# Two transformer blocks: score and maximum products on half of TensorE's rows, maxima reduced two heads wide, loops written out

### Which function is being tuned?

```python
scores = jnp.einsum('bhtd,bhsd->bhts', q, k) / scale
causal = jnp.tril(jnp.ones((t, t), dtype=bool))
scores = jnp.where(causal, scores, -jnp.inf)
probs = jax.nn.softmax(scores, axis=-1)
attn = jnp.einsum('bhts,bhsd->bhtd', probs, v)
```

### What does the change do?

Score and maximum products read only the 64-partition half that holds their head: the partition slice picks the half, and the zero rows of the keys fall away. A maximum block holds both heads of one or two pairs, each head in a bank of its own, and is reduced by one instruction over both banks; there are two such buffers (four banks) where there were three of one bank. The mask is added by four products of 64 rows (two halves of the rows, two heads). The transposed maxima go to the next score bank instead of MT; a list of all fills of the score banks gives the counts to wait for. Within a step the maximum blocks stand in two places instead of four. The loops over quads are written out on all engines.

```diff
+BUFS = 2
 
 
 
 def blocks_of(c):
-    full = [(i, j, 1, k, CH) for k in range(c) for i in range(TPC) for j in range(4)]
-    return full + [(i, j, n, c, (i + 1) * P) for i, n in ((0, 4), (1, 2), (2, 1), (3, 1)) for j in range(0, 4, n)]
+    return full + [(i, a, n, c, (i + 1) * P) for i, n in ((0, 2), (1, 2), (2, 1), (3, 1)) for a in range(0, 2, n)]
...
-    cost = [n * width + P // 2 for _, _, _, n, _, width in BLOCKS]
+    cost = [2 * n * width + P for _, _, _, n, _, width in BLOCKS]
...
+def fills():
+
+    out = []
+    for L in range(2):
+        out.append((L, 0, "rows", 0))
+        for g in range(QUADS):
+            for u in range(NSTEP):
+                rows_at = START_ROWS_AT if g == 0 and u < CUT else ROWS_AT
+                out += [(L, g, u, 0), (L, g, u, 1)]
+                if u in rows_at and g + rows_at[u][0] < QUADS:
+                    out.append((L, g + rows_at[u][0], "rows", rows_at[u][1]))
+                out += [(L, g, u, 2), (L, g, u, 3)]
+    return out
+
+
+FILLS = fills()
+FILL = {name: n for n, name in enumerate(FILLS)}
+FILLED = [len(FILLS) // 2, len(FILLS)]
...
+        halves = sb("halves", [P, 2, 2 * P])
+        tri = sb("tri", [P, 2, 2 * P], BF16)
+        pick = [tri[:, 0, 0:P], tri[:, 1, 0:P]]
+        mask = [tri[:, 0, P:], tri[:, 1, P + P // 2:]]
         Qn = sb("Qn", [P, 2, 3 * CH], BF16)
-        Kn = sb("Kn", [P, 2, 2, 3 * CH], BF16)
+        Kn = sb("Kn", [P, 2, 3 * CH], BF16)
...
+        Kr = sb("Kr", [P, 2, T], BF16)
...
         ST = psum("ST", [P, RING, 512])
-        MX = psum("MX", [P, RING, 512])
+        MX = psum("MX", [P, 2 * BUFS, 512])
         OT = psum("OT", [P, 512])
-        MT = psum("MT", [P, 512])
...
             def max_block(L, g, b):
 
                 n = NMAX * (QUADS * L + g) + b
-                c, i, j0, heads, k, width = BLOCKS[b]
+                c, i, a0, pairs, k, width = BLOCKS[b]
                 Q, at = q_src(c)
                 K = Kr if c == NC - 1 else Kn
                 if b == 0 or BLOCKS[b - 1][0] != c:
...
                         pe.wait_ge(s_n[c], 64 * (QUADS * L + g + 1))
                 if c == NC - 1 and BLOCKS[b - 1][4] != k or b == MAX_END[2]:
                     pe.wait_ge(s_kr[k], 32 * (QUADS * L + g + 1))
-                if not (L == 0 and isinstance(g, int) and g == 0 and b < RING):
-                    pe.wait_ge(s_red, n - 2 if b >= RING - 1 else n - 1)
-                for h in range(heads):
-                    j = j0 + h
-                    dst = MX[:, b % RING, h * width:(h + 1) * width]
-                    mm = pe.matmul(dst, Q[:, j // 2, at + i * P:at + (i + 1) * P],
-                                   K[:, j // 2, j % 2, k * CH:k * CH + width], start=True, stop=k < c)
+                if n >= BUFS:
+                    pe.wait_ge(s_red, n - BUFS + 1)
+                for p in range(pairs):
+                    a = a0 + p
+                    dst = [MX[:, 2 * (n % BUFS) + h, p * width:(p + 1) * width] for h in range(2)]
+                    for h in range(2):
+                        rows = slice(ROWS * h, ROWS * h + MROW)
+                        mm = pe.matmul(dst[h], Q[rows, a, at + i * P:at + (i + 1) * P],
+                                       K[rows, a, k * CH:k * CH + width], start=True, stop=k < c)
                     if k == c:
-                        mm = pe.matmul(dst[:, i * P:(i + 1) * P], ident16[:, :], mask_ts[:, :], start=False, stop=True)
+                        for part, n0 in enumerate((0, P // 2)):
+                            for h in range(2):
+                                rows = slice(ROWS * h, ROWS * (h + 1))
+                                mm = pe.matmul(dst[h][:, i * P + n0:(i + 1) * P], pick[part][rows, :],
+                                               mask[part][rows, :], start=False, stop=part == 1)
                 mm.then_inc(s_max, 1)
 
             def max_rows(L, g, c):
                 n = NC * (QUADS * L + g) + c
+                fill = FILL[L, g, "rows", c]
                 pe.wait_ge(s_nmax, n + 1)
-                pe.wait_ge(s_mrow, n)
+                if fill >= RING:
+                    pe.wait_ge(s_exp, fill - RING + 1)
                 for i in range(TPC):
-                    mm = pe.matmul(MT[0:12, i * P:(i + 1) * P],
+                    mm = pe.matmul(ST[0:12, fill % RING, i * P:(i + 1) * P],
                                    nmax[:, c % 2, 4 * i:4 * i + 4, :].rearrange("p j k -> p (j k)"), ident16[:, :],
                                    start=True, stop=True)
-                mm.then_inc(s_mtp, 1)
+                mm.then_inc(s_st, 1)
 
             def scores(L, g, u, j):
                 G = QUADS * L + g
-                idx = 4 * (NSTEP * G + u) + j
+                fill = FILL[L, g, u, j]
                 c, tiles = STEPS[u]
                 Q, at = q_src(c)
                 K = Kr if c == NC - 1 else Kn
                 if u == STEP0[c] and j == 0:
                     pe.wait_ge(s_mq[c % 2], 64 * (2 * G + c // 2 + 1))
-                if not (L == 0 and isinstance(g, int) and g == 0 and 4 * u + j < RING):
-                    pe.wait_ge(s_exp, idx - 2)
-                bank = ST[:, (4 * u + j) % RING, :]
+                if fill >= RING:
+                    pe.wait_ge(s_exp, fill - RING + 1)
+                bank = ST[:, fill % RING, :]
+                p0 = ROWS * (j % 2)
                 for tile, t0, col in tiles:
-                    mm = pe.matmul(bank[:, col:col + CH - t0], K[:, j // 2, j % 2, tile * P:(tile + 1) * P],
-                                   Q[:, j // 2, at + t0:at + CH], start=True, stop=True)
+                    mm = pe.matmul(bank[:, col:col + CH - t0], K[p0:p0 + MROW + 3, j // 2, tile * P:(tile + 1) * P],
+                                   Q[p0:p0 + MROW + 3, j // 2, at + t0:at + CH], start=True, stop=True)
                 mm.then_inc(s_st, 1)
 
...
                 def max_blocks(part):
 
                     if more or not ahead:
-                        for b in range(first + count * part // 4, first + count * (part + 1) // 4):
+                        for b in range(first + (count * part + 1) // 2, first + (count * (part + 1) + 1) // 2):
                             max_block(L, g + ahead, b)
 
                 scores(L, g, u, 0)
                 max_blocks(0)
                 scores(L, g, u, 1)
-                max_blocks(1)
                 if u >= LAG:
                     sums(L, g, u - LAG, new)
                 elif not new:
                     sums(L, g - 1, NSTEP + u - LAG, False)
-                max_blocks(2)
                 if u in rows_at and (more or not rows_at[u][0]):
                     max_rows(L, g + rows_at[u][0], rows_at[u][1])
                 scores(L, g, u, 2)
-                max_blocks(3)
+                max_blocks(1)
                 if not more and u >= OUT_STEP:
                     out_stages(L, u - OUT_STEP, EARLY)
                 scores(L, g, u, 3)
...
-                with pe.Fori(0, QUADS - 1) as g:
+                for g in range(QUADS - 1):
...
             def keep_rows(L, g, c):
-                n = NC * (QUADS * L + g) + c
-                act.wait_ge(s_mtp, n + 1)
-                act.activation(mrow[:, c % 2, :], MT[0:12, :], ACT.Copy).then_inc(s_mrow, 1)
+                fill = FILL[L, g, "rows", c]
+                act.wait_ge(s_st, fill + 1)
+                act.activation(mrow[:, c % 2, :], ST[0:12, fill % RING, :], ACT.Copy).then_inc(s_exp, 1)
...
-                        if j == 3 and u in rows_at and (more or not rows_at[u][0]):
+                        if j == 2 and u in rows_at and (more or not rows_at[u][0]):
...
+                        fill = FILL[L, g, u, j]
+                        act.wait_ge(s_st, fill + 1)
                         if not (new and u < SLOTS):
                             act.wait_ge(s_pv, NSTEP * G + u - SLOTS + 1)
-                        act.activation(probs[:, u % SLOTS, j, 0:WIDTH[u]], ST[:, (4 * u + j) % RING, 0:WIDTH[u]],
+                        act.activation(probs[:, u % SLOTS, j, 0:WIDTH[u]], ST[:, fill % RING, 0:WIDTH[u]],
                                        ACT.Exp).then_inc(s_exp, 1)
...
                 for b in range(MAX_END[c - 1] if c else 0, MAX_END[c]):
-                    _, i, j, heads, k, width = BLOCKS[b]
+                    _, i, a0, pairs, k, width = BLOCKS[b]
                     dve.wait_ge(s_max, NMAX * G + b + 1)
-                    dve.reduce_max(maxp[:, c % 2, 4 * i + j:4 * i + j + heads, k],
-                                   MX[:, b % RING, 0:heads * width].rearrange("p (h n) -> p h n", h=heads), AX_X)\
-                       .then_inc(s_red, 1)
+                    heads = slice(4 * i + 2 * a0, 4 * i + 2 * (a0 + pairs))
+                    dve.reduce_max(maxp[:, c % 2, heads, k].rearrange("p (a h) -> p h a", h=2),
+                                   MX[:, 2 * (b % BUFS):2 * (b % BUFS) + 2, 0:pairs * width].rearrange(
```

(67 more changed lines are left out.)

30 lines of the change are left out of this document (11 added, 19 removed).

### What does the profiler show before the change?

One profiled execution on the slowest core, in us unless ns is written; L12 is line 12 of the kernel. 1 busy time (PEld: TensorE's weight loads), 2 busy tenths in 40 slices (PEclk: granted clock), 3 DMA queues, 4 the chain that ended last, 5 costly groups with the idle time before them and its releaser, 6 DMA issues.

```text
span 1176.5 us, 22670 instructions
## 1 busy us (share of the span) xinstructions
PE 1105.9 (94%) x6752; PEld 450.2 (38%) x6752; DVE 830.1 (71%) x1624; ACT 697.2 (59%) x1368; POOL 176.8 (15%) x327
## 2 busy tenths in 40 slices
PE   6689999899999999997799999999999999899996
PEld 3232333333333334464233333333333334445544
DVE  7999888788878884337998888888888854400402
ACT  2155667677767778744356777677677778421320
POOL 7400002011100221312100020002011300100000
PEclk9699999999999999999999999999999999999998
DMA  5640000001010100005300010100001000000000
GB/s 190 222 174 15 29 22 15 19 27 35 2 33 13 34 2 2 2 1 188 102 1 28 16 35 7 36 21 15 15 28 34 1 2 1 1 0 1 19 0 18
DMA packets 37719, 41.33 MB, mean 35 GB/s; under 512 B 4208, under 2 KB 35952, under 8 KB 37488
## 3 DMA queue, kind: packets, MB, share of 16 engines
q1 hardware_dynamic: 36080, 32.79, 9.1%
q10 hardware_dynamic: 1536, 7.29, 1.7%
HBM read 26.03 MB, written 13.63 MB: 34 GB/s over the span
## 4 chain that ended last, share of the span: by engine, by line
PE 77%; DVE 15%; issue 3%; ACT 2%; DMA 1%; SPq 1%; POOL 0%; ACTq 0%; POOLq 0%; DVEq 0%
PE OT L642 21%; PE ST L624 18%; PE MX L596 17%; DVE maxp L1028 12%; PE ST L822 9%; PE MX L759 2%; PE MX L599 2%; ACT work L887 2%; PE ST L773 1%; PE MX L706 1%; PE ST L811 1%; PE MT L607 1%; DVE X L1072 1%; PE OT L751 1%; PE MT L727 1%
## 5 line engine op out<-in xcount | busy, mean ns | idle before, releaser
L1028 DVE TENSOR_REDUCE maxp<-MX 128x1 f32<-128x512 f32 (+3 forms) x1120 | 683.0, 668 | 102.8 <-PE MX L596 51.7
L887 ACT ACTIVATE work<-ST 128x512 f32<-128x512 f32 (+1 forms) x1152 | 580.9, 575 | 267.2 <-PE ST L624 263.1
L642 PE MATMUL OT<-work,Vq 128*32 128x512 f32 (+3 forms) x2560 | 294.7, 542 | 1.6 <-POOL work L464 1.6
L596 PE MATMUL MX<-Kn,Qn 128*128 128x512 bf16 (+3 forms) x768 | 252.0, 352 | 24.4 <-DVE maxp L1028 14.7
L624 PE MATMUL ST<-Qn,Kn 128*128 128x512 bf16 (+3 forms) x768 | 218.9, 341 | 9.8 <-issue 5.3
L596 PE MATMUL MX<-Kr,Qr 128*128 128x512 bf16 (+3 forms) x512 | 178.3, 363 | 4.0 <-DVE maxp L1028 3.7
L624 PE MATMUL ST<-Qr,Kr 128*128 128x512 bf16 (+3 forms) x512 | 156.4, 360 | 2.0 <-ACT work L887 0.5
L596 PEld LDWEIGHTS MX<-Kn,Qn 128*128 128x128 bf16 x768 | 74.7, 98 | 179.4 <-DVE maxp L1028 149.4
L822 PE MATMUL ST<-work,W 128*128 128x512 f32 x256 | 110.2, 592 | 0.0
L624 PEld LDWEIGHTS ST<-Qn,Kn 128*128 128x128 bf16 x768 | 70.7, 98 | 86.4 <-ACT work L887 40.5
L461 POOL TENSOR_TENSOR waited<-mhalf 128x4 f32<-128x4 f32 x96 | 19.0, 198 | 555.7 <-ACT work L887 555.7
(11 more groups left out here) (114 smaller groups left out, 623.3 us busy)
## 6 DMA issues: line engine op xcount, KB each, us to landing
Kr<-k_all SPq DMA_DIRECT2D x64, 96.0 KB, 2.3
Qn<-q_all SPq DMA_DIRECT2D x48, 96.0 KB, 2.3
Kn<-k_all SPq DMA_DIRECT2D x48, 96.0 KB, 2.3
W<-pack ACTq DMA_DIRECT2D x1, 3658.0 KB, 15.5
q_all<-O SPq DMA_DIRECT2D x8, 384.0 KB, 2.7
k_all<-O SPq DMA_DIRECT2D x8, 384.0 KB, 3.3
q_all<-O SPq DMA_DIRECT2D x8, 256.0 KB, 3.0
k_all<-O SPq DMA_DIRECT2D x8, 256.0 KB, 3.3
```

What stands on the lines that cost most here:

```text
L596: mm = pe.matmul(dst, Q[:, j // 2, at + i * P:at + (i + 1) * P], K[:, j // 2, j % 2, k * CH:k * CH + width], start=True, stop=k < c)
L642: mm = pe.matmul(OT[32 * j:32 * j + 32, t0:CH], Vq[:, tile, j, :], probs[:, u % SLOTS, j, col:col + CH - t0], start=(tile == 0), stop=(u i ...
L887: act.activation(probs[:, u % SLOTS, j, 0:WIDTH[u]], ST[:, (4 * u + j) % RING, 0:WIDTH[u]], ACT.Exp).then_inc(s_exp, 1)
L1028: dve.reduce_max(maxp[:, c % 2, 4 * i + j:4 * i + j + heads, k], MX[:, b % RING, 0:heads * width].rearrange("p (h n) -> p h n", h=heads), ...
```

### What were the times without the change?

| | |
|---|---|
| median of 3 runs | 1177.52 us |
| the profiled execution, its span | 1176.5 us |
| TensorE matmul busy | 1105.9 us (94%) |
| TensorE weight load busy | 450.2 us (38%) |
| VectorE busy | 830.1 us (71%) |
| ScalarE busy | 697.2 us (59%) |
| GpSimd busy | 176.8 us (15%) |
| chain that ended last | PE 77%, DVE 15%, issue 3%, ACT 2% |

### Faster or slower?

New time over old: 0.944, so faster.

The changed kernel takes 1111.53 us (median of 4 runs, 1110.74 to 1115.28) against 1177.41 us before: ratio 0.944, 95% interval 0.943 to 0.946, 65.9 us less. VectorE's own loop over the quads stays in the changed kernel; the loops of the other four engines are the ones written out. The profiled execution of the changed kernel is the longest of its four (1115.28 us), so that the two profiles differ by 63.0 us and not by 65.9.

What follows compares the result with a forecast made beforehand. TensorE (about 85 us) and VectorE (80 and some 4) were to bound an iteration, taken at 91 us; six iterations save 69 us, starts 4 to 6 each, last steps 2 to 4 each, together about 85: 1092 us, range 1055 to 1135.

Steps and rivals of the forecast that it cites:

- that of the starts: Start of each attention, where VectorE already sets the pace: a gain of 4 to 6 us each.
- the six middle turns: Six loop iterations between start and end of the attentions: 91 us each, 11 to 12 us less, together 69 us.
- the last steps: End of each attention, where ScalarE's exponentials limit: a gain of 2 to 4 us each.
- The main cause: Eight 512-column products per step overlap on row halves: 1.3 us instead of 1.83, TensorE about 85 us per iteration.
- The new limit: VectorE's row maxima stay: floor of 80 us and some 4 us of combining per iteration, near TensorE's 85.
- The saving of a wide reduction: VectorE's row maxima: a reduction twice as wide saves one fixed part, 0.06 to 0.09 us, or 5 us per quad.
- The gap at the loop's turn: Turn of the loop over quads: writing the loop out removes a 2.77 us gap, counted within the iteration's gain.
- The rival, put at 1190 us: Attention products do not overlap, doubled mask products, two buffers stall TensorE more: about 1190 us; slower was given 0.06.

### Why was the prediction right, and where it missed?

The forecast was 1092 us with a range of 1055 to 1135 and a chance of 0.92 for faster; measured were 1111.5 us, a gain of 66 where 85 were expected. The direction and the range held, and one term of the sum, that of the starts, had the wrong sign. Between the two profiled executions, 63.0 us apart, the six middle turns gained 8.9 us more than forecast, the two starts came out 23.9 us worse and the last steps 7.0 us worse. In part these errors cancel, by luck.

**The main cause held.** Before, TensorE set the pace of the attention: busy 103.9 of 107.5 us per turn (from the end of a quad's fourth chunk to that of the next quad), with eight 512-column products in a row at 0.21 us each. With all parts of the change but the 64-row products, the kernel takes 1175.1 us, hardly less than the 1177.4 before; with them it takes 1111.5 us. These 63.6 us are the cause of the result: two heads' products on the two halves of the rows run side by side (starts 0.01 us apart in the trace), a step falls from 2.83 to 2.40 us, and TensorE's busy time per turn from 102.5 us (that kernel without 64-row products) to 84.6 us. The eight products and the waits among them shrink only from 1.83 to 1.40 us. In the step looked at, the second pair of maximum products waited for VectorE's reduction and the last score product for ScalarE's exponential, so that they started one after the other (0.40 us apart) and not side by side. The Trainium skill, page TensorEngine Tiling (Array Packing), section Theoretical Speedup, gives up to 2x for a contraction of at most 64 rows; here it is 1.3x for the eight. The prediction counted 1.3 us for them, and 85 us of TensorE per quad. That 85 meets 84.6 is partly luck: it was worked out for a window of 102.5 us, 5 us shorter than a turn.

**The new limit held.** The prediction said that the row maxima stay and then limit as well, at about 84 us of VectorE per quad. They are 83.7 us, small combining operations included. The saving of a wide reduction was put at 0.06 to 0.09 us, or 5 us per quad; the reductions fell from 683.0 to 640.1 us over eight quads, 5.4 each, which is 0.08 us for each of the 544 reductions saved. With the maxima taken over half of the columns the turn fell only from 93.1 to 88.1 us, while VectorE's busy time fell from 83.7 to 48.6: neither engine alone holds it. That two nearly full engines do not reach their floor was right, at 93.1 us, or 94.0 as a mean of the six turns, against a forecast of 91.

**The turns gained more than forecast.** The 91 us were set against an iteration of 102.5 us, a window that was cut too short; from one chunk's end to the same one of the next quad it is 107.5, or 107.0 as a mean of the six. So six turns gave 77.9 us and not 69. The gap at the loop's turn, read as 2.77 us, was worth a little less: with the written-out loops alone, one turn took 3.3 us less but the six on average 2.1, and the kernel 1167.2 us instead of 1177.3.

**The step that failed is that of the starts.** They were to gain 4 to 6 us each, because VectorE sets the pace there and its reductions get shorter; they lost 5.6 and 8.3 us. The reading that VectorE limited before was right: in the second chunk of the first quad of block 2 the row maxima had 92.5% of the chain of the work that ended last. Two things were wrong.

First, the shorter reductions did not shorten the stretch, even at full clock. With all parts of the change but the 64-row products, VectorE's busy time in this chunk fell from 28.7 to 26.9 us and the chunk stayed at 29.3 us, at a granted clock of 1.00. With the 64-row products and every maximum product issued twice it was 29.3 us as well, also at 1.00. VectorE now waits more between its reductions (they have 54% of the chain in both kernels, where they had 92.5%); which of the other parts of the change causes this (two wide buffers for three narrow ones, or the order within a step) was not tried.

Second, the forecast took TensorE's clock as given. In the second chunk of the first quads TensorE ran at full clock before (1.00); in the changed kernel it is granted 0.77 and 0.59 there and stands in the chain itself, and the chunk takes 31.1 and 35.7 us instead of 29.4 each. With the doubled maximum products the profiled run had the clock at 1.00 and took 29.3 us in both blocks, with 50 matmuls more. If the clock is the cause, it accounts for 8.1 of the 13.9 us lost. (That profiled run was the shortest of four; in all, that kernel took 1118.0 us, no less than the changed one.)

The other 5.8 us lie ahead of it, up to the end of the first chunk (80.0 instead of 76.1 us, and 96.7 instead of 94.7). Without the 64-row products, but with the rest of the change, these stretches take 78.1 and 93.9 us, so the 64-row products have 1.9 and 2.8 us of them. The granted clock is lower there too (0.70 against 0.87, and 0.85 against 0.96). The doubled products did not help (80.9 and 97.7 us), and what part the clock has is open. Why the clock falls is open as well. TensorE, faster now, waits more for VectorE there, and the doubled products with their clock of 1.00 would fit that as a cause; but the kernel before, given 64-row products beside its 128-row masks, had 0.59 in the same second chunk with TensorE shown busy for 38.0 of 39.6 us.

**The last steps** were to gain 2 to 4 us each, with ScalarE's exponentials as the limit. From the second chunk of the last quad on, block 1 gained 1.6 and block 2 lost 2.6 us. The loss is in the third chunk of block 2, 33.2 us at a granted clock of 0.85, where block 1 took 29.0 us at 1.00 with the same instructions. The fourth chunk of the last quad, which has no maxima beside it, takes 36.84 us before and 36.96 after. Its chain is mostly TensorE's in both: sums 36% before and 33% after, score products 31% and 26%, the product of the output stages 11% and 14%, and ScalarE's exponentials only 8% and 10%. Faster score products changed nothing there; what holds it was not tried.

**The rival, put at 1190 us,** held that the products would not overlap, that the doubled masks would cost and that two wide buffers would stall TensorE. The first did not come true. On the buffers it had the right sign: the change without its 64-row products takes 7.9 us more than the written-out loops alone. On the masks it is the other way round: had they stayed one 128-row product per head, half as many, the kernel would take 1164.6 us instead of 1111.5. It is not the number of products that counts here but their kind. A 48-row product and a 128-row one, both of 128 columns, start 0.16 us apart, two 128-row ones 0.05 us. The Trainium skill, page TensorEngine Tiling (Array Packing), section Key Properties, says that a change of tiling mode drains TensorE; the trace agrees, with about 0.1 us at each change.

The 64-row products alone, put into the kernel before with its 128-row masks, made it slower, 1338.0 us. At full clock the fourth chunk was only 1.7 us longer there (46.0 instead of 44.3 us); the larger part of the loss goes with the granted clock, as in a third chunk of 56.0 us at 0.57 that took 35.6 us at 1.00 before. Why the clock fell there and hardly in the changed kernel with 128-row masks (1.00 in five of the six middle turns, 0.95 in the other) was not tried.

### What carries over to other kernels?

When two contractions of at most 64 rows stand next to each other, put them on the two halves of the rows and, as here, in different banks, and bring everything between them, masks included, into the same form; what is left over in the other form can cost most of the gain (53 of 66 us here). Price the change per engine: the gain ends where the next engine stands, here VectorE, so that 17.9 us less of TensorE per turn gave 12.2. Read a period of a loop between two marks of the same kind, as a window that is cut short shifts every term worked out from it. And where another engine already sets the pace, a gain for that stretch needs more than the saving of that engine's busy time: look at its waits, and allow for a lower clock of TensorE.

### What was not expected of the hardware?

- Changing only the rows of the products (and with it the pairing of heads in the narrow diagonal blocks), in a kernel where TensorE was 94% busy, brought long stretches of low clock (mean 0.79 over a turn of the quads, 0.834 over the program), although TensorE was still shown busy for 124 of 133 us.
- A change between 48-row and 128-row products costs about 0.1 us each way, and 512 masks of 128 rows between 64-row products cost 53 us in all.
- A stretch with more matmuls took less time: 234 in 29.25 us at clock 1.00, 184 in 35.71 us at 0.59. And the same 230 matmuls of the changed kernel took 29.0 us at 1.00 and 33.2 us at 0.85 in one execution.
- Runs of the other kernels with 64-row products scatter more (1108 to 1126 us, 1325 to 1349 us, 1153 to 1178 us) than those of the changed kernel (1110.7 to 1115.3) and of the kernel before (1176.0 to 1179.3). Within the kernel with doubled products the time follows the mean clock, but between kernels it does not: at 0.946 that kernel took 1126.0 us, and the changed one 1111.5 us at 0.944.
